# Edge stage of a graph network: compare rows and mixed messages in PSUM, transposes through two banks, edges counted by TensorE

## The edit

The comparison row `iota_p` and the row of block numbers `iota_q` are copied once to a PSUM bank, and the compares read them there (`iota_q` from the third chunk on). The mixed messages are written back over the gathered ones in PSUM and no longer to the SBUF tile `mt`; `mix`, `relu_high` and `low` take two units (8 tiles) at a time, and `scatter` comes one unit later. The turned tiles go through two PSUM banks in turn, so that the cast of a unit's `TA` becomes two of half the size, and `TD` shares the banks. The count of edges for each source block is made by TensorE, by 22 matmuls with a triangle and 22 with a column of ones, and the sum so far is kept in one row of 49 numbers; VectorE's reduction over the one-hot array, its cast and its running sum are gone.

```diff
             def before(c):
...
-                pe.matmul(ps_x, tri16[:, :], q_cnt[:, :], start=True, stop=False)
-                pe.matmul(ps_x, ones16[:, :], q_sum[c % 2][:, :], start=False, stop=True).then_inc(S("before"), 1)
+                for dst, w in ((ps_x, tri16), (ps_taken, ones16)):
+                    for u in range(U):
+                        last = pe.matmul(dst, w[:, :], q_hot[:, u, :], start=u == 0, stop=c == 0 and u == U - 1)
+                    if c > 0:
+                        last = pe.matmul(dst, ones[0:1, 0:w.shape[1]], taken[c % 2][0:1, :], start=False, stop=True)
+                last.then_inc(S("before"), 1)
...
-            def turn_and_count(g):
+            def fill(g, kind):
...
+                f = FILL[g, kind]
                 pe.wait_ge(S("hots"), g + 1)
-                if g >= 1:
-                    pe.wait_ge(S("ta_kept"), g)
+                if f >= 2:
+                    pe.wait_ge(S("fill_kept"), f - 1)
...
-                act.activation(TA[:, i % 2, :, t0 * P:(t0 + n) * P].rearrange("p k (t n) -> p t k n", n=P), ps_ta[:, 0:n, :, :],
-                               ACT.Copy, scale=ONE8, saturate=False).then_inc(S("ta_kept"), 1)
...
+                    t1, m = t0 + 2 * kind, len(fill_tiles(g, kind))
+                    act.activation(TA[:, i % 2, :, t1 * P:(t1 + m) * P].rearrange("p k (t n) -> p t k n", n=P),
+                                   ps_fill[f % 2][:, 0:2 * P * m].rearrange("p (t k n) -> p t k n", k=2, n=P),
+                                   ACT.Copy, scale=ONE8, saturate=False).then_inc(S("fill_kept"), 1)
...
                 if k == 0:
-                    do(TT(q_hot[:, :, :], qh[:, at]..., iota_q[:, :].unsqueeze(1)..., ALU.is_equal))
-                    if c > 0:
-                        dve.wait_ge(S("before"), c)
-                    do(dve.tensor_reduce(q_cntf[:, :], q_hot[:, :, :].rearrange("p u q -> p q u"), AX, ALU.add))
-                    CP(q_cnt[:, :], q_cntf[:, :])
-                    TT(q_sum[(c + 1) % 2][:, :], q_sum[c % 2][:, :], q_cntf[:, :], ALU.add).then_inc(S("counted"), 1)
+                    iq = iota_q[:, :] if c < 2 else ps_iota_q
+                    TT(q_hot[:, :, :], qh[:, at]..., iq.unsqueeze(1)..., ALU.is_equal).then_inc(S("counted"), 1)
...
-                at = iota_p[:, :].unsqueeze(1).to_broadcast([P, n, P])
+                at = ps_iota_p.unsqueeze(1).to_broadcast([P, n, P])
                 TT(r_hot[g % 3][:, 0:n, :], at, RB[i % 2][:, t0:t0 + n, D + HEADS].unsqueeze(2).to_broadcast([P, n, P]), ALU.is_equal, saturate=False)
                 TT(d_hot[i % 2][:, t0:t0 + n, :], at, RB[i % 2]..., ALU.is_equal, saturate=False).then_inc(S("hots"), 1)
...
-                STT(mt[g % 3][:, 0:n, :], RB[i % 2][:, t0:t0 + n, 0:D], scale_s[:, 0:1], ps_gat[g % 2][:, 0:n, :], ALU.mult, ALU.add).then_inc(S("mixed"), 1)
+                v = ps_gat[m % 2][:, 0:n, :]
+                STT(v, RB[i % 2][:, t0:t0 + n, 0:D], scale_s[:, 0:1], v, ALU.mult, ALU.add).then_inc(S("mixed"), 1)
...
-                STT(Y[g % 3][:, 0:n, D:2 * D], mt[g % 3][:, 0:n, :], 0.0, Y[g % 3][:, 0:n, 0:D], ALU.max, ALU.subtract).then_inc(S("split"), 1)
+                STT(Y[m % 3][:, 0:n, D:2 * D], ps_gat[m % 2][:, 0:n, :], 0.0, Y[m % 3][:, 0:n, 0:D], ALU.max, ALU.subtract).then_inc(S("split"), 1)
...
+            do(CP(ps_iota_p, iota_p[:, :]))
+            do(CP(ps_iota_q, iota_q[:, :]))
```

More of the change, by code:

```diff
@@ L1084, in gnn_kernel @@
         tri16 = sb("tri16", [P, P], F16)
-        ones16 = sb("ones16", [P, P], F16)
+        ones16 = sb("ones16", [P, 1], F16)
         iota_p = sb("iota_p", [P, P])
@@ L1130, in gnn_kernel @@
         q_hot = sb("q_hot", [P, U, NB], F16)
-        q_cntf = sb("q_cntf", [P, NB])
-        q_cnt = sb("q_cnt", [P, NB], F16)
-        q_sum = [sb(f"q_sum{n}", [P, NB], F16) for n in range(2)]
+        taken = [sb(f"taken{n}", [P, NB]) for n in range(2)]
         same_q = sb("same_q", [P, U, U], F16)
@@ L1138, in gnn_kernel @@
         rankI = sb("rankI", [P, 3, U], I32)
-        mt = [sb(f"mt{n}", [P, UNIT, D]) for n in range(3)]
-        Y = [sb(f"Y{n}", [P, UNIT, 2 * D + 1], F16) for n in range(3)]
+        Y = [sb(f"Y{n}", [P, 2 * UNIT, 2 * D + 1], F16) for n in range(3)]
         wd = [sb(f"wd{n}", [P, TILES, 6]) for n in range(2)]
@@ L1169, in gnn_kernel @@
         ps = ctx.enter_context(nc.psum_tensor("ps", [P, 8, 512], F32))
-        ps_ta = ps[:, 3:5, :].rearrange("p b (t k n) -> p (b t) k n", k=2, n=P)
-        ps_gat = [ps[:, 5 + n, 0:UNIT * D].rearrange("p (t f) -> p t f", f=D) for n in range(2)]
+        ps_fill = [ps[:, 3 + n, :] for n in range(2)]
+        ps_gat = [ps[:, 5 + n, :].rearrange("p (t f) -> p t f", f=D) for n in range(2)]
         ps_z = ps[:, 7, 0:2 * D + 1]
         ps_x = ps[:, 1, 408:408 + NB]
-        ps_dt = ps[:, 2, :]
+        ps_taken = ps[0:1, 1, 408 + NB:408 + 2 * NB]
+        ps_iota_p, ps_iota_q = ps[:, 2, 0:P], ps[:, 2, P:P + NB]
         pieces_at = {}
@@ L1179, in gnn_kernel @@
             pieces_at.setdefault(n * 26 // 21, []).append((PRO + n // PIECES, n % PIECES))
-        STEPS = NU + 4
+        STEPS = NU + 5
+        PAIRED = -(-UNITS // 2)
         PAIR0 = (0, 4, 8, PAIRS)
@@ L1186, in unit, with turned_at, fill_tiles, pair @@
             return i, u, UNIT * u, min(UNIT, TILES - UNIT * u)
+        FILL = {}
+        for g_ in range(NU):
+            for kind in (0, 1, 2):
+                if kind != 1 or unit(g_)[3] > 2:
+                    FILL[g_, kind] = len(FILL)
+        def turned_at(g):
+            return FILL[g, 1 if unit(g)[3] > 2 else 0] + 1
+        def fill_tiles(g, kind):
+            return range(2 * kind, min(2 * kind + 2, unit(g)[3]))
+        def pair(g):
+            i, u = divmod(g, UNITS)
+            return i * PAIRED + u // 2, u % 2 == 1 or u == UNITS - 1
+        def pair_end(m):
+            i, v = divmod(m, PAIRED)
+            return i * UNITS + min(2 * v + 2, UNITS)
+        def pair_tiles(m):
+            i, v = divmod(m, PAIRED)
+            t0 = 2 * UNIT * v
+            return i, t0, min(2 * UNIT, TILES - t0)
         def last_chunk(i):
@@ L2001, in load_row @@
                 if i >= 2:
-                    sp.wait_ge(S("mixed"), UNITS * (i - 1))
+                    sp.wait_ge(S("mixed"), PAIRED * (i - 1))
                     sp.wait_ge(S("wd_kept"), i - 1)
@@ L2015, in store_row @@
                 sp.dma_start(d_hots[i], hot[:, P + b * ROWB:P + (b + 1) * ROWB].bitcast(F32)).then_inc(S(f"stored{b}"), 16)
-                sp.wait_ge(S("ta_kept"), UNITS * (i + 1))
+                sp.wait_ge(S("fill_kept"), turned_at(UNITS * (i + 1) - 1))
                 sp.dma_start(r_turned[i], TA[:, b, 0, :].bitcast(F32)).then_inc(S(f"stored{b}"), 16)
                 sp.dma_start(adj[i], TA[:, b, 1, :].bitcast(F32)).then_inc(S(f"stored{b}"), 16)
-                sp.wait_ge(S("dt_kept"), UNITS * (i + 1))
+                sp.wait_ge(S("fill_kept"), FILL[UNITS * (i + 1) - 1, 2] + 1)
                 sp.dma_start(d_turned[i], TD[:, b, :].bitcast(F32)).then_inc(S(f"stored{b}"), 16)
@@ L2161, in piece @@
                     products(c, k - 3)
-            def turn_and_count(g):
+            def fill(g, kind):
                 i, u, t0, n = unit(g)
+                if (g, kind) not in FILL:
+                    return
+                f = FILL[g, kind]
                 pe.wait_ge(S("hots"), g + 1)
-                if g >= 1:
-                    pe.wait_ge(S("ta_kept"), g)
[L2168 to L2182, removed]
+                if f >= 2:
+                    pe.wait_ge(S("fill_kept"), f - 1)
+                if kind == 2:
+                    for k in range(n):
+                        last = pe.matmul(ps_fill[f % 2][:, k * P:(k + 1) * P], d_hot[i % 2][:, t0 + k, :], ident8, start=True, stop=True)
+                else:
+                    for k in fill_tiles(g, kind):
+                        t, at = t0 + k, 2 * P * (k % 2)
+                        last = pe.matmul(ps_fill[f % 2][:, at:at + 2 * P].rearrange("p (k n) -> p k n", k=2), r_hot[g % 3][:, k, :], ident_and(i % 2, t),
+                                         start=True, stop=t < NB)
+                        if t == NB:
+                            last = pe.matmul(ps_fill[f % 2][:, at + P:at + 2 * P], ident8, ident8, start=False, stop=True)
+                last.then_inc(S("filled"), 1)
             def gather(g):
                 i, u, t0, n = unit(g)
-                pe.wait_ge(S("ta_kept"), g + 1)
-                if g >= 2:
-                    pe.wait_ge(S("mixed"), g - 1)
+                m = pair(g)[0]
+                pe.wait_ge(S("fill_kept"), turned_at(g))
+                if m >= 2:
+                    pe.wait_ge(S("split"), m - 1)
                 if g == 0:
@@ L2194, in gather @@
                     for half in range(2):
-                        last = pe.matmul(ps_gat[g % 2][:, k, :], TA[:, i % 2, 0, t * P:(t + 1) * P], G[:, q, half, :], start=half == 0, stop=half == 1)
```

(87 more changed lines are left out.)

## The computation

```python
features = H[id_Xe[0]]                                  # 64 features of the source node
M_in = jnp.concatenate([features, Xe], axis=1)          # and 64 of the edge
Y = jax.nn.relu(M_in @ M_W.T + M_b)
Z = jax.ops.segment_sum(Y, id_Xe[1], num_segments=H.shape[0])
...
h = jax.nn.relu(gcn_conv(x, W1, b1, src, dst, n))       # later layers: the same src and dst
```

## Where the time went without the edit

| | before |
|---|---|
| median of 3 runs | 4115.56 us (4107.88 to 4116.1) |
| the profiled execution's own time | 4112.81 us |
| its span | 4110.9 us |
| mean granted TensorE clock | 0.836 |
| busy over the span: TensorE, VectorE, ScalarE, GpSimd | 62%, 75%, 43%, 50% |
| first and last start of a GpSimd indirect DMA (L2118) | 37.0 us and 2323.6 us |
| busy from 1200 to 1600 us: TensorE, VectorE, ScalarE, GpSimd | 227.79, 343.67, 243.09, 312.29 us |
| chain that ended last, by engine | GpSimd 42%, VectorE 19%, TensorE 18%, "issue" 15%, ScalarE 3% |

### Profiler output for the unedited kernel

The page is one execution under the profiler, slowest core; times in us unless marked ns, Lnnn a source line. Parts: engine busy times, 40 slices in busy tenths (PEclk is TensorE's granted clock), DMA queues, the critical chain, the costliest instruction groups (busy, mean ns, idle before and its releaser), DMA issues.

```text
span 4110.9 us, 80939 instructions
## 1 busy us (share of the span) xinstructions
PE 2567.6 (62%) x31311; PEld 2059.3 (50%) x31311; DVE 3075.0 (75%) x5877; ACT 1760.7 (43%) x3279; POOL 2044.9 (50%) x2034
## 2 busy tenths in 40 slices
PE   3555555655555555555555559885777767739593
PEld 2444444544444444454444445455666666735252
DVE  5888888888888888888888650238999999980405
ACT  1466566656565665565665610003444444410000
POOL 4677777777777777777777400003333333300000
PEclk9788888888888888888888879997777898759796
DMA  7456565565566555565654337543444444435461
GB/s 170 154 204 215 210 209 185 185 223 204 191 219 217 200 195 185 207 220 184 215 197 152 112 151 287 237 187 119 155 155 155 155 155 155 155 129 225 167 258 38
DMA packets 224920, 753.81 MB, mean 183 GB/s; under 512 B 68653, under 2 KB 82797, under 8 KB 218264
## 3 DMA queue, kind: packets, MB, share of 16 engines
q1 hardware_dynamic: 171736, 690.67, 46.0%
q0 software_dynamic: 52800, 57.90, 4.7%
HBM read 433.12 MB, written 315.25 MB: 182 GB/s over the span
## 4 chain that ended last, share of the span: by engine, by line
POOL 42%; DVE 19%; PE 18%; issue 15%; ACT 3%; SPq 1%; DMA 1%; POOLq 0%; DVEq 0%; ACTq 0%
POOL cells L2118 42%; PE ps L1394 13%; DVE MB L1896 4%; ACT MB L1771 2%; DVE SC L1845 1%; SPq L1979 1%; DVE SC L1849 1%; PE ps L1680 1%; DVE QE L1881 1%; PE ps L1407 1%; ACT HK L1760 1%; PE ps L1286 1%; DVE VL L1851 1%; DVE LQ L1883 1%; DVE m L1869 1%
## 5 line engine op out<-in xcount | busy, mean ns | idle before, releaser
L2118 POOL DMA_INDIRECT cells<-rows,idx x1628 | 1767.3, 1086 | 553.5 <-issue 494.8
L2170 PE MATMUL ps<-hot,r_hot 128*128 128x256 fp8e4 x2450 | 442.8, 310 | 975.7 <-DVE hot L2397 947.0
L2273 ACT ACTIVATE TA<-ps 128x1024 fp8e4<-128x1024 f32 (+1 forms) x637 | 634.1, 996 | 851.2 <-PE ps L2170 827.6
L2170 PEld LDWEIGHTS ps<-hot,r_hot 128*128 128x128 fp8e4 x2450 | 211.9, 106 | 1120.7 <-DVE hot L2397 1087.9
L2396 DVE TENSOR_TENSOR r_hot<-iota_p,RB 128x512 fp8e4<-128x512 f32 (+1 forms) x637 | 424.3, 666 | 235.1 <-DMA RB<-cells 231.6
L1810 POOL TENSOR_TENSOR step<-ext 50x129 f32<-50x129 f32 x49 | 92.1, 1881 | 1007.5 <-ACT ext L1779 1007.5
L1394 PE MATMUL ps<-AR,T 128*128 128x512 fp8e4 (+1 forms) x2744 | 532.3, 356 | 34.8 <-DVEq L1252 34.8
L2397 DVE TENSOR_TENSOR hot<-iota_p,RB 128x512 fp8e4<-128x512 f32 (+1 forms) x637 | 423.3, 665 | 0.0
L1394 PEld LDWEIGHTS ps<-AR,T 128*128 128x128 f16 x2744 | 270.7, 99 | 287.5 <-DVEq L1252 36.0
L2279 ACT CAST TD<-ps 128x512 fp8e4<-128x512 f32 (+1 forms) x637 | 361.7, 568 | 0.0
L2409 DVE SCALAR_TENSOR_TENSOR Y<-mt,Y 128x256 f16<-128x256 f32 (+1 forms) x637 | 263.8, 414 | 81.5 <-ACT Y L2292 81.1
(11 more groups left out here) (268 smaller groups left out, 4669.6 us busy)
## 6 DMA issues: line engine op xcount, KB each, us to landing
AR<-adj SPq DMA_DIRECT2D x196, 800.0 KB, 9.7
cells<-empty SPq DMA_DIRECT2D x49, 1750.0 KB
RB<-cells SPq DMA_DIRECT2D x49, 1750.0 KB, 7.9
xe<-edge_attr SPq DMA_DIRECT2D x73, 704.0 KB
d_hots<-hot SPq DMA_DIRECT2D x49, 800.0 KB
r_turned<-TA SPq DMA_DIRECT2D x49, 800.0 KB
adj<-TA SPq DMA_DIRECT2D x49, 800.0 KB
d_turned<-TD SPq DMA_DIRECT2D x49, 800.0 KB
```

What stands on the lines that cost most here:

```text
L2118: g.indirect_dma_start(out=cells, out_offset=bass.IndirectOffsetOnAxis(ap=idx[c % 4][0:m, u:u + 1], axis=0), in_=rows[c % 4][0:m, u, :], i ...
L2170: last = pe.matmul(ps_ta[:, k, :, :], r_hot[g % 3][:, k, :], ident_and(i % 2, t), start=True, stop=t < NB)
L2273: act.activation(TA[:, i % 2, :, t0 * P:(t0 + n) * P].rearrange("p k (t n) -> p t k n", n=P), ps_ta[:, 0:n, :, :], ACT.Copy, scale=ONE8, s ...
```

## Expected

GpSimd's 1628 indirect DMAs (1767.3 us busy, 494.8 us of gaps) were taken to bound the edge stage. Of 205 us lost to VectorE's accesses about 45 us would stay, a gain of 160 us: 3955 us, between 3920 and 4000.

## On the chip

Change in run time: -4.4%.

| | before | after |
|---|---|---|
| median | 4111.72 us (4106.05 to 4116.1, 4 runs) | 3932.88 us (3923.57 to 3934.97, 4 runs) |
| ratio | 1 | 0.9561, 95% interval 0.954 to 0.9583 |
| span of the profiled execution | 4110.9 us | 3933.1 us |
| busy: TensorE, VectorE, ScalarE, GpSimd | 2567.6, 3075.0, 1760.7, 2044.9 us | 2693.2, 2824.4, 1817.7, 1852.9 us |
| indirect DMAs of GpSimd: busy, mean, idle before them | 1767.3 us, 1086 ns, 553.5 us | 1575.5 us, 968 ns, 552.7 us |

The account below looks back on a forecast made before the run.

Parts of the forecast that it names:

- The main cause: Edge stage: VectorE operations with two SBUF operands lengthen GpSimd's indirect DMAs; one operand in PSUM was to gain 160 us.
- The ceiling of 205 us: Indirect DMAs in the edge stage: mean 1.086 us against 0.96, 0.126 us times 1628, lost to VectorE's accesses.
- the residue: Delay left after the change: two operations on same_q and a few small ones, some 0.6 us per chunk, about 45 us.
- The step that a smaller load on VectorE and the two banks bring nothing by themselves: Edge stage: VectorE and ScalarE have slack, so work taken off is worth little; two cast pieces cost ScalarE 0.2 us per unit.
- the reduction: VectorE's reduction, dropped by the change: has one input, lies off the path, and its loss hardly counts.
- The tail: After the last indirect DMA, about 70 us: moves by a few us either way; the layers behind don't change.
- The way to a slower kernel: Shared banks add TensorE-ScalarE round trips: units 3.7 us for 3.5, some 130 us more, GpSimd starves, 4240 us; slower 0.04.

## Afterwards

### Why the prediction was right in its cause and off in three terms

**The main cause is as forecast.** GpSimd's 1628 indirect DMAs pace the edge stage, one that begins under a VectorE instruction with two SBUF operands is lengthened, and the change moves one operand of nearly all of those into PSUM. Their mean fell from 1086 to 968 ns, 191.8 us in all; the kernel took 3932.88 us in place of 4111.72 us. With the compare rows put in PSUM and the tiles turned through two banks, and nothing else of the change, it took 3940.06 us at an unchanged VectorE load, and with the two banks alone 4075.5 us; with only the compare rows put back into SBUF, the changed kernel took 4027.93 us. So the rows in PSUM are worth 95 to 135 us, by what stands beside them.

**The ceiling of 205 us was right, the residue was mis-sized.** The forecast took 0.126 us times 1628 as all that there was to gain; over an undisturbed 0.956 us it was 211 us. It left 45 us of that to the two operations on same_q (the tile in which the edges of a chunk are compared with each other), with a few small ones, by 0.6 us in each chunk. About 19 us were left in all (968 ns against 956, times 1628), some 9 of them under same_q, and that is why the last indirect DMA started 192.5 us earlier and not 160. A start has to fall inside such an instruction to lose anything, and then as a rule loses only its remainder. With instructions of 0.6 and 0.35 us every 1.26 us, a random meeting costs (0.6 x 0.6 + 0.35 x 0.35) / 2 / 1.26 = 0.19 us per chunk, 14 us in all; that estimate could be made from the trace of before.

**The step that a smaller load on VectorE and the two banks bring nothing by themselves failed in part.** It held for the reduction, as the forecast said: with the count on TensorE, the kernel took 4057.15 us without VectorE's reduction and 4056.96 us with it. But moving the count alone brought 58 us and the two banks alone 40 us, where the sum had nothing for either. They don't add up with the rest: in both, indirect DMAs lose less under the same compares (means of 1051 and 1055 ns), because they begin at other instants of them, and once the compares hold nothing up there is nothing left to gain in that way. Which detail moves the starts was not found. In its time the whole change can't be told from rows and banks alone (3932.88 and 3940.06 us, ratios 0.9561 and 0.9582 with overlapping intervals). In the edge stage it is ahead, with indirect DMAs 16.0 us shorter (1575.5 and 1591.5 us), which fits the low half: still with two SBUF operands in the kernel with rows and banks alone, it cost them 18 us there and under 1 us in the changed one. The profiled execution gives back 12 us of that in the node layer behind the stage.

**The tail was to move by a few us, with the layers behind unchanged, and grew by 14.7 us.** The last row, from the last indirect DMA to the last sum, went from 44.0 us (2323.6 to 2367.6) to 47.3 us (2131.1 to 2178.4). The node layer right behind went from 22.0 us (2367.90 to 2389.90) to 34.2 us (2178.70 to 2212.93), while TensorE's granted clock was at half. The stretches around it, before:

```profile
2340.00:2360.00 20.00, 12.18 (x179) 9.95 (x178) 17.61 (x38) 16.86 (x30) 0.00 (x0) 0.97 0.19 78
2360.00:2380.00 20.00, 13.46 (x136) 12.16 (x137) 13.60 (x32) 13.96 (x24) 0.00 (x0) 0.83 0.59 228
2380.00:2400.00 20.00, 9.36 (x88) 9.22 (x87) 14.13 (x17) 4.11 (x10) 0.00 (x0) 0.81 1.02 419
```

and after (stretch, length, busy time and instructions of TensorE, its weight loads, VectorE, ScalarE and GpSimd, then granted clock, DMA share, GB/s):

```profile
2160.00:2180.00 20.00, 11.77 (x157) 8.88 (x157) 14.84 (x26) 14.38 (x27) 0.00 (x0) 0.93 0.32 129
2180.00:2200.00 20.00, 17.45 (x87) 17.46 (x88) 6.86 (x17) 8.29 (x14) 0.00 (x0) 0.50 0.85 338
2200.00:2220.00 20.00, 12.57 (x62) 12.38 (x62) 10.08 (x12) 2.65 (x6) 0.00 (x0) 0.50 0.68 279
```

0.50 is the lower of the two levels, 1.2 GHz of 2.4; the layer of before had 0.83 and 0.81. The change's units of eight tiles are not the reason. With the two banks alone and units of four, the same layer had 0.51 and 0.50 and took 34.2 us (2317.32 to 2351.55), and so it did with the count on TensorE and the reduction kept (34.2 us). In the other six kernels it took 22.0 to 22.4 us, and three of those have the units of eight, as the changed kernel with its rows back in SBUF (22.4 us). What sets the level was not found, and with one profiled execution of each kernel it isn't shown whether it goes with the kernel or with the execution.

**The way to a slower kernel, units made longer by the further hand-overs (4240 us), didn't come.** ScalarE's two casts of 601 ns in place of one of 1027 ns, and the further hand-overs, starved nobody: GpSimd's idle time stayed at 552.7 us (553.5 before). It was nearer than the forecast thought, though. With two more compares per chunk on VectorE, 188.9 us in all, the changed kernel took 4035.92 us and GpSimd waited 157.5 us for rows, so that VectorE has about 188.9 - 103 = 86 us of slack in the stage.

### What to carry to other kernels

When GpSimd's DMAs pace a stage, look at the spread of one instruction and not at its mean: 0.96 us as a rule and 1.2 to 1.9 us at times meant here that something held it up, and the timeline named the VectorE instruction that ran when it began. A constant operand in PSUM made that instruction harmless at no cost in its own time (683 ns for 687 in the largest group). Before pricing parts of a change that all act on the same meetings, take their common ceiling first: the two banks and the count brought 40 and 58 us alone here, while the compare rows with the banks already gave 176 us of the 179 that the whole change gave. And once the pacing engine is freed, the next stream is close behind.

### What the runs showed of the hardware

- An indirect DMA of GpSimd loses the remainder of the VectorE instruction with two SBUF operands that it begins under (1.88 us in place of 0.96 under the 128x1078 compare). In the kernel before, 565 of the 588 that began at least 0.045 us into one, with 0.1 us or more of it left, lost the remainder less 0.045 us, to within 0.02 us; the other 23 lost more, as the next compare held them up too. In the changed kernel with its rows back in SBUF it was all 372 of 372 (last chunk left out in each). With the count on TensorE alone four took 2.81 to 2.82 us, through q_hot and both compares behind it. In the changed kernel, 792 began in the same way under an instruction with at most one operand in SBUF (a scalar not counted), and none took over 0.05 us more than 0.956.
- Where the indirect DMA begins in the first 0.045 us of such an instruction it went either way: 47 of 49 were held up in the kernel before, and 5 of 80 in the changed kernel with its rows back in SBUF. Those that weren't made the 128x512 compare 0.06 us longer (0.74 us on average in the latter kernel, in place of 0.68).
- Changes that left the compares as they were (the count on TensorE, the two banks) moved the busy time of the indirect DMAs by 57 and 50 us of 1767; which detail of them shifts the starts was not found.
- A compare of 128x512 takes 683 ns with its row in PSUM and 687 ns with it in SBUF; one of 128x1078 takes 1268 and 1276 ns.
- The granted clock of TensorE in the same node layer was about 0.50 or 0.81 to 0.85, and with the lower one the layer was 12 us longer (34.2 us for 22.0 to 22.4).
